# Reordering a TensorE-bound kernel: tile 10's products, the routing matrix, the front stages and the last store

**Trace summary.** The page is one execution under the profiler, slowest core; times in us unless marked ns, Lnnn a source line. Parts: engine busy times, 40 slices in busy tenths (PEclk is TensorE's granted clock), DMA queues, the critical chain, the costliest instruction groups (busy, mean ns, idle before and its releaser), DMA issues.

```text
span 182.9 us, 4032 instructions
## 1 busy us (share of the span) xinstructions
PE 170.9 (93%) x1335; PEld 121.2 (66%) x1335; DVE 129.2 (71%) x315; ACT 71.6 (39%) x165; POOL 63.8 (35%) x93
## 2 busy tenths in 40 slices
PE   6998899998989988999999999999879999899992
PEld 2766564664656765666777676767668778588881
DVE  4599989967575683687979768767454699545941
ACT  0471763472654461663466435653032300022000
POOL 6266803021332508653752842032045623220000
PEclk9999999999999999999999999999999999999999
DMA  3898940689382633875252446253131464523993
GB/s 108 290 292 200 274 142 7 218 225 341 124 271 72 233 122 87 284 192 182 81 181 72 106 153 164 64 142 82 43 128 35 125 219 122 182 104 137 371 350 114
DMA packets 25548, 30.36 MB, mean 166 GB/s; under 512 B 7448, under 2 KB 16536, under 8 KB 25528
## 3 DMA queue, kind: packets, MB, share of 16 engines
q1 hardware_dynamic: 21728, 20.05, 34.5%
q0 software_dynamic: 3328, 9.96, 18.1%
q10 hardware_dynamic: 472, 0.09, 0.3%
HBM read 19.34 MB, written 6.55 MB: 142 GB/s over the span
## 4 chain that ended last, share of the span: by engine, by line
PE 70%; DVE 11%; DMA 5%; issue 4%; ACT 4%; SPq 3%; POOL 1%; POOLq 0%; ACTq 0%; DVEq 0%
PE ps_all L1211 17%; PE ps_all L1160 7%; PE ps_all L1116 5%; PE ps_all L1062 5%; PE ps_all L1127 4%; PE ps_all L1185 4%; PE ps_all L1164 3%; PE ps_all L1215 3%; PE ps_all L1183 3%; DMA x_all<-in_L_cond_lora_B_w 3%; DMA WT<-L_dram,idx_l 3%; PE ps_all L1352 2%; PE ps_all L1043 2%; PE ps_all L1138 2%; DVE x_all L586 2%
## 5 line engine op out<-in xcount | busy, mean ns | idle before, releaser
L1211 PE MATMUL ps_all<-G,xT_all 128*128 128x512 f32 x192 | 52.3, 407 | 0.0
L1211 PEld LDWEIGHTS ps_all<-G,xT_all 128*128 128x128 f32 x192 | 34.1, 189 | 10.4 <-issue 4.6
L340 POOL DMA_INDIRECT wsel<-in_L_cond_W_sess,idx_w x16 | 16.2, 1015 | 51.9 <-PE ps_all L1116 41.3
L586 DVE TENSOR_TENSOR xT_all<-ps_all,xT_all 128x512 fp32r<-128x512 f32 (+2 forms) x37 | 18.8, 508 | 13.8 <-ACT xT_all L410 13.1
L476 ACT ACTIVATE gel<-ps_all,bsess 128x256 f32<-128x256 f32 x64 | 25.1, 476 | 4.1 <-PE ps_all L1116 4.0
L352 POOL DMA_INDIRECT lz<-L_z_dram,idx_l x16 | 15.7, 981 | 26.9 <-PE ps_all L1198 25.4
L410 ACT ACTIVATE xT_all<-ps_all 128x512 fp32r<-128x512 f32 (+1 forms) x36 | 16.2, 454 | 15.3 <-PE ps_all L1198 8.8
L1160 PE MATMUL ps_all<-W,cT 128*128 128x512 f16 x64 | 21.2, 381 | 0.9 <-DVE x_all L586 0.9
L586 DVE TENSOR_TENSOR x_all<-x_all,ps_all 128x512 f32<-128x512 f32 x23 | 14.7, 683 | 10.2 <-PE ps_all L1352 8.3
L361 POOL DMA_INDIRECT WT<-L_dram,idx_l x16 | 15.7, 980 | 16.3 <-PE ps_all L1215 13.0
L410 ACT ACTIVATE f<-ps_all 128x512 f16<-128x512 f32 x16 | 9.5, 597 | 21.9 <-PE ps_all L1160 21.9
(11 more groups left out here) (184 smaller groups left out, 266.7 us busy)
## 6 DMA issues: line engine op xcount, KB each, us to landing
out<-x_all SPq DMA_DIRECT2D x16, 256.0 KB, 2.7
x_all<-in_x SPq DMA_DIRECT2D x3, 1024.0 KB, 8.2
az<-AT SPq DMA_DIRECT2D x44, 64.0 KB
L_dram<-xT_all SPq DMA_DIRECT2D x4, 512.0 KB, 4.4
Wbs<-AT SPq DMA_DIRECT2D x20, 64.0 KB
x_all<-in_L_ffn_W SPq DMA_DIRECT2D x2, 512.0 KB, 4.8
x_all<-in_L_cond_base_weight SPq DMA_DIRECT2D x4, 256.0 KB, 6.8
x_all<-in_L_cond_lora_B_w SPq DMA_DIRECT2D x4, 256.0 KB, 6.7
```

What stands on the lines that cost most here:

```text
L340: nc.gpsimd.indirect_dma_start(wsel[:, u, :], None, W_sess.rearrange("s c h -> (s c) h"), bass.IndirectOffsetOnAxis(idx_w[:, t:t + 1], 0)) ...
L586: return nc.vector.tensor_tensor(o, a, bb_, op)
L1211: mm(dst, xT_all[:, t, a * KC + j, :], G[:, c, j, :], start=i == 0, stop=False, skip_group_check=True)
```

**Timings so far.**

- time, median of 3 runs (lowest to highest): 184.45 us (184.35 to 184.71)
- profiled execution: time, span: 184.65 us, 182.9 us
- TensorE (PE) busy: 170.9 us, 93%
- VectorE (DVE) busy: 129.2 us, 71%
- ScalarE (ACT) busy: 71.6 us, 39%
- GpSimd (POOL) busy: 63.8 us, 35%
- granted TensorE clock, mean: 0.999
- one output store, issue to landing: 2.7 us

**Task.**

```python
# layer 1: per-session two-step projection, time mask, 4-bit dequantized product
h = gelu(einsum('bct,bch->bht', x * cmask, W_sess[ids]) + b_sess[ids])       # h = 64
c = (einsum('bht,hs->bst', h, W2) + b2) * tmask
f = c.astype(float16) @ dequantize(qweight, qzeros, scales) + bias
x = x + f                                                                    # "x1"
# layer 2: base product with per-row-group LoRA, then a routed low-rank FFN
y = x @ base_weight.T + base_bias + (x @ A_lora[ids2].T) @ B_lora[ids2].T
H, z = y @ W.T + b, y @ A                                                    # rank 32
Hs, d = H[:, 1::2, :8], z[:, 1::2] @ LiMEs.T
logits = 0.5 * Hs / max(abs(Hs)) + 0.5 * d / max(abs(d))                     # maxima over the whole input
probs = softmax(logits); mask = sigmoid((probs - second_largest(probs)) / 0.5)
w = normalize(probs * mask)
x = x + H + (z * (repeat(w, 2) @ LiMEs)) @ Bmat * 0.5
```

**Modification.** Eight products of tile 10 run before the last f and x1 products, and ten of tile 11 before the routing's transpose; tile 12 is redistributed around the z transposes. BD, the routing matrix, is built in the loop, and the addition of cz to the last columns of zall stands behind the routing weights. The last tile is added and stored in halves, the second half through ScalarE's queue. In front, Rz is built ahead of the zero points, the first gelu follows the first of four copies, x1's transposes of tile 0 stand ahead of c's of tile 2, Bmat's split stands later, two warm-up products are gone, and three products of tile 0 stand ahead of `hidden(6)`. Two of the L stores and the row for crow are issued by GpSimd in place of SyncE, with a semaphore for each store.

```diff
@@ -118,7 +118,7 @@
         lA_raw = x_all[:, 12:16, :]
         gel_flat = gel[:, :, :].rearrange("p j t -> p (j t)")
         scale16, zero16 = c16[:, 1, :], bias16[:, :]
-        qz_nib = gel_flat[:, D:2 * D].bitcast(I32).rearrange("p (e m) -> p e m", e=8)
+        qz_nib = gel_flat[:, 0:D].bitcast(I32).rearrange("p (e m) -> p e m", e=8)
         bbS = xT_part(8, 0, KC * P).rearrange("p (j n) -> p j n", j=KC)
         L_st = xT_part(9, 0, 4 * D).rearrange("p (m s n) -> p m s n", m=2, s=2)
         f32r_row = xT_part(9, 4 * D, D)
@@ -176,7 +176,7 @@
         names_dma = ["ids", "w2", "bsess_in", "W0", "W1", "fA", "li", "q", "qz", "sc", "bias", "lA", "Wb0", "Wb1", "Wb2", "Wb3", "bb",
                      "crow_in", "bz_in", "Bm", "lrow", "x0", "x1", "x2", "x3", "x4"] + [f"lB{m}" for m in range(KC)]
         dma = {n: sem("dma_" + n) for n in names_dma}
-        s_L_st = [sem("L_stored0"), sem("L_stored1")]
+        s_L_st = [sem(f"L_stored{m}") for m in range(KC)]
         s_Lz_st = sem("L_z_stored")
         s_const, s_masks, s_hmask, s_rowsel, s_blk, s_bbz = (sem(n) for n in (
             "const_ready", "masks_ready", "hmask_ready", "rowsel_ready", "blk_ready", "bbS_zeroed"))
@@ -266,7 +266,7 @@
             def store_L(m):
                 sp.wait_ge(s_Llo, m + 1)
                 sp.dma_start(L_dram[m * P:(m + 1) * P, :].rearrange("p (s n) -> p s n", s=2),
-                             L_st[:, m % 2, :, :].bitcast(F32)).then_inc(s_L_st[m % 2], 16)
+                             L_st[:, m % 2, :, :].bitcast(F32)).then_inc(s_L_st[m], 16)
 
             def fetch_az(t):
                 if t >= NAZ:
@@ -286,19 +286,16 @@
             load_x("x4", 12, 16)
             fetch_az(1)
             fetch_az(2)
-            sp.wait_ge(s_Bm_split, 1)
-            sp.dma_start(crow[3 * R32:P, :], row(b).to_broadcast([R32, D])).then_inc(dma["crow_in"], 16)
-            store_L(2)
-            store_L(3)
             for t in range(NAZ, NT):
                 fetch_az(t)
 
             for t in FINISH:
                 sp.wait_ge(s_fin, finished[t])
-                sp.dma_start(out_rows[t * P:(t + 1) * P, :], x_all[:, t, :]).then_inc(s_out, 16)
-            for m in range(2):
-                sp.wait_ge(s_L_st[m], 16 * KC // 2)
-            sp.wait_ge(s_out, 16 * NT)
+                cols = slice(0, TH if t == FINISH[-1] else D)
+                sp.dma_start(out_rows[t * P:(t + 1) * P, cols], x_all[:, t, cols]).then_inc(s_out, 16)
+            for m in range(KC):
+                sp.wait_ge(s_L_st[m], 16)
+            sp.wait_ge(s_out, 16 * (NT + 1))
 
         @block.gpsimd
         def _(pool):
@@ -375,18 +372,34 @@
             nc.gpsimd.tensor_tensor(rowsum[:, 0:2], rowsel[:, 0:4:2], rowsel[:, 1:4:2], ALU.add)
             nc.gpsimd.tensor_tensor(rowsum[:, 2:3], rowsel[:, 0:1], rowsel[:, 2:3], ALU.add).then_inc(s_rowsel, 1)
 
+            def store_L(m):
+                pool.wait_ge(s_Llo, m + 1)
+                pool.dma_start(L_dram[m * P:(m + 1) * P, :].rearrange("p (s n) -> p s n", s=2),
+                               L_st[:, m % 2, :, :].bitcast(F32)).then_inc(s_L_st[m], 16)
+
             for n in range(NT + 4):
                 if n + NW < NT:
                     gather_w(n + NW)
+                if n == 4:
+                    store_L(2)
+                    pool.wait_ge(s_Bm_split, 1)
+                    pool.dma_start(crow[3 * R32:P, :], row(b).to_broadcast([R32, D])).then_inc(dma["crow_in"], 16)
+                if n == 5:
+                    store_L(3)
                 if 1 <= n and NW <= n + 3 < NT:
                     mask_w(n + 3)
                 if n == 4:
                     pool.wait_ge(s_Lz_st, 16)
+                if n == NT:
+                    pool.wait_ge(s_hid, NT)
+                    link(nc.gpsimd.memset(blk, 1.0))
+                    band(blk, [[-NE, NT], [0, NE]], NE)
+                    pool.sem_inc(s_blk, 1)
                 if n >= 4:
                     gather_lz(n - 4)
                 if n == S_MAIN:
-                    for m in range(2):
-                        pool.wait_ge(s_L_st[m], 16 * KC // 2)
+                    for m in range(KC):
+                        pool.wait_ge(s_L_st[m], 16)
                     pool.wait_ge(s_crowp, 1)
                     gather_L(0)
                     gather_L(1)
@@ -395,10 +408,6 @@
                     gather_L(3)
                 if n >= S_MAIN + 3 and (n - S_MAIN) % 2 == 1:
                     gather_L((n - S_MAIN - 1) // 2 + 3)
-            pool.wait_ge(s_hid, NT)
-            link(nc.gpsimd.memset(blk, 1.0))
-            band(blk, [[-NE, NT], [0, NE]], NE)
-            pool.sem_inc(s_blk, 1)
             nc.gpsimd.memset(zp[:, :, 3, 4:R32], 0.0).then_inc(s_zones, 1)
             nc.gpsimd.memset(zp[:, :, 3, 0:4], 1.0).then_inc(s_zones, 1)
             for t in range((NT + 3 - S_MAIN - 1) // 2 + 4, NT):
@@ -442,7 +451,7 @@
             def L_hi(m):
                 act.wait_ge(s_Lp, m + 1)
                 if m >= 2:
-                    act.wait_ge(s_L_st[m % 2], 16)
+                    act.wait_ge(s_L_st[m - 2], 16)
                 copy(L_st[:, m % 2, 0, :], ps_7[:, :]).then_inc(s_Lhi, 1)
 
             def A_hi(k):
@@ -469,10 +478,11 @@
                 if t == 0:
                     act.wait_ge(s_bs, 1)
                     act.wait_ge(s_idp, 1)
-                    act.wait_ge(s_z16, 1)
                 else:
                     act.wait_ge(s_cond, t)
                 for j in GELU:
+                    if t == 0 and j == 0:
+                        act.wait_ge(s_z16, 1)
                     nc.scalar.activation(gel[:, j, :], ps[j][:, 0:TH], ACT.Gelu,
                                          bias=bsess[:, BT * t + j:BT * t + j + 1]).then_inc(s_gelu, 1)
 
@@ -501,8 +511,8 @@
                 if t == 8:
                     act.wait_ge(s_crowp, 1)
                 if t == 9:
-                    for m in range(2):
-                        act.wait_ge(s_L_st[m], 16 * KC // 2)
+                    for m in range(KC):
+                        act.wait_ge(s_L_st[m], 16)
                     act.wait_ge(s_bst, 1)
                 if t == 12:
                     act.wait_ge(s_Lp, KC)
@@ -517,9 +527,10 @@
             WT_hi(3)
             Wb_hi(2)
             Wb_hi(3)
-            for m in range(KC):
+            lB_hi(0)
+            gelu(0)
+            for m in range(1, KC):
                 lB_hi(m)
-            gelu(0)
             for k in range(KC):
                 G_hi(k)
             gelu(1)
@@ -571,6 +582,8 @@
             for q in range(4):
                 act.wait_ge(s_zTp, q + 1)
                 copy(zT[:, 4 * q:4 * q + 4, :].rearrange("p t c -> p (t c)"), ps[5 + q % 2][:, :]).then_inc(s_zTs, 1)
+            act.wait_ge(s_fin, NT + 1)
+            act.dma_start(out_rows[FINISH[-1] * P:, TH:D], x_all[:, FINISH[-1], TH:D]).then_inc(s_out, 16)
 
         @block.vector
         def _(dve):
@@ -795,16 +808,16 @@
             Wb_lo(3)
             dve.wait_ge(dma["q"], 16)
             link(ts_(q_i, q_i, q_shift[:, 0:1], None, ALU.logical_shift_right))
-            dve.wait_ge(s_qz, 8)
-            nc.vector.tensor_copy(zero16.rearrange("p (m e) -> p e m", e=8), qz_nib).then_inc(s_z16, 1)
-            dve.wait_ge(s_z16, 1)
-            dve.wait_ge(dma["sc"], 16)
             dve.wait_ge(s_WTlo, KC)
             nc.vector.memset(Rz[:, :, NZ:ZW], 0.0)
             nc.vector.tensor_copy(Rz[:, :, 2 * NE:NZ], fA[:, :, :])
             dve.wait_ge(s_D2p, 1)
             nc.vector.tensor_copy(Rz[:, :, 0:NE], banks[:, 0:KC, 0:NE])
             nc.vector.tensor_copy(Rz[:, :, NE:2 * NE], d2.rearrange("p (j e) -> p j e", e=NE)).then_inc(s_Rz, 1)
+            dve.wait_ge(s_qz, 8)
+            nc.vector.tensor_copy(zero16.rearrange("p (m e) -> p e m", e=8), qz_nib).then_inc(s_z16, 1)
+            dve.wait_ge(s_z16, 1)
+            dve.wait_ge(dma["sc"], 16)
             link(unpack(0))
             link(unpack(1))
             time_mask(0)
@@ -838,12 +851,12 @@
             cT_copy(2)
             make_x1(1)
             x_lo(0)
-            split_Bmat()
             L_lo(2)
             make_c(3)
             time_mask(4)
             f_bias(2)
             make_x1(2)
+            split_Bmat()
             x_lo(1)
             cT_copy(3)
             L_lo(3)
@@ -892,6 +905,12 @@
                     make_x1(n - 1)
                 if n + 1 < NT:
                     time_mask(n + 1)
+                if n == NT + 2:
+                    dve.wait_ge(dma["lrow"], 16)
+                    dve.wait_ge(s_blk, 1)
+                    dve.wait_ge(s_cond, NT)
+                    link(tt(BD.rearrange("p (t r) -> p t r", t=NT), blk[:, :, 0:1].to_broadcast([P, NT, R32]),
+                            lrow[:, :].unsqueeze(1).to_broadcast([P, NT, R32]), ALU.mult))
 
             dve.wait_ge(s_zc, NT)
             link(tt(zall[:, :, 0:2 * NE], zall[:, :, 0:2 * NE], cz[:, 0:2 * NE].unsqueeze(1).to_broadcast([P, NT, 2 * NE]), ALU.add))
```

(41 more changed lines are left out.)

**Outcome.** Faster: a run takes 2.8% less time than it did.

The changed kernel takes 179.24 us (median of 4 runs, 179.10 to 179.92) against 184.47 us, a ratio of 0.972 with a 95% interval of 0.9693 to 0.9747: 5.2 us faster. The forecast was 179.9 us, with a range of 178.3 to 181.9. The profiled execution took 179.24 us.

The account below looks back on a forecast made before the run. The prediction took TensorE, busy for 93% of the span, to bound the kernel. Its terms 2.5 (end) + 0.3 (halves) + 0.9 (c waits) + 0.9 (Rz, gelu, warm-up) = 4.6 us took 184.45 to 179.9 us, range 178.3 to 181.9.

Parts of the forecast that it names:

- The end: Tiles 10 and 11 fill two x1 waits and the routing wait: 0.9 + 1.0 + 0.8 = 2.7 us counted, 2.5 kept.
- The routing chain leaves VectorE only partly: Routing matrix and added constant hid waits for an exp and a matmul; reason for keeping 2.5 of 2.7 us.
- The c waits: In front, x1 transposes fill one wait for c and Bmat's split leaves the other's path: 0.9 of 1.1 us.
- Rz, the gelu and the warm-up products: In front, 1.4 us of waits for Rz and gelu, plus two warm-up products fewer: 0.9 us kept, VectorE being busy.
- Tile 0's products: Three products ahead of hidden(6): given nothing, since TensorE would wait longer for the gather of L rows behind hidden(6).
- The last tile in halves: At the kernel's end, halving the last tile saves perhaps 0.3 us of a store that takes 2.7 us.
- The slower side: GpSimd-issued crow row and L stores land late, holding up tile 0's products, hidden(6) and gathers: about 185.3 us; slower 0.04.
- The sum: Whole kernel: 2.5 + 0.3 + 0.9 + 0.9 = 4.6 us saved, from 184.45 to 179.9 us.

**Why the prediction was right, and where it was not.**

The main cause: TensorE sets the pace of this kernel, and the change filled the places where it stood idle. Its work stayed at 170.4 us, after 170.9, while the span fell from 182.9 to 177.5 us and the time from 184.47 to 179.24 us. The end, from the last tile's routing columns to the last delta product, gave 2.8 us of it, and the front, up to the seventh tile's hidden products, 2.1. The 5.4 us between the two profiled executions (184.65 and 179.24 us) are 5.2 between the medians.

**The end: 2.5 us forecast, 2.78 measured.** The forecast said that eight products of tile 10 would fill the waits of 0.9 and 1.0 us for the last two x1, that ten of tile 11 would then cover the wait for the routing weights, and that less work would be left behind it. The stretch from the last tile's routing columns to the last delta product fell from 35.76 to 32.98 us. With tile 10's products put back alone the two waits returned (0.9 and 1.1 us) and the stretch grew by 1.76 us. With tiles 11 and 12 put back alone TensorE waited 2.10 us for the weights, and the execution at full clock took 181.58 us. So filling an idle place moved the wait to the next one, and it became a gain only because later work was there to cover that too. With the whole end put back the stretch grew by 2.66 us, not by the 4.5 us of its parts (1.76, about 2.3, and 0.43 for the routing chain). I kept 2.5 of the 2.7 us that I counted, and the whole count came.

**The routing chain leaves VectorE only partly: right.** Two operations of 0.69 us, 1.4 us in all, left the chain; it had hidden a wait for a matmul and one for an exp, which now show as 0.65 and 0.45 us, and the weights come 0.43 us sooner after the last tile's columns. With the chain put back alone the stretch grew by 0.43 us. In the changed kernel the two engines meet almost exactly: VectorE has the weights ready at 153.93 us, TensorE takes them at 153.99. The forecast had not worked out how close this would be. The old wait of 0.75 us and the eight products moved away, 1.84 us, leave 2.6 us to cover; ten products are 2.3 us; the shorter chain closes the gap, and with the chain put back TensorE waited 0.27 us.

**The c waits: 0.9 us forecast, 0.96 measured.** The fourth tile's hidden products were 1.20 us early, the fifth's 2.13 (the second figure less the 1.17 us had ahead of the c waits is 0.96).

**Rz, the gelu and the warm-up products: 0.9 us forecast, 1.17 measured, with the wrong limit.** I cut 1.4 us to 0.9 because VectorE was over 90% busy there and might become the next limit. It did not: none of TensorE's waits in the changed kernel's front, past the very first, is for VectorE (four of the other runs show one, of 0.2 to 0.7 us, for the split of the base weight near 10 us, where the kernel before had 0.3). The next limit is the loads. The first hidden products now start 0.09 us behind the landing of the first load of x, at 17.07 us. The first W2 products came 1.58 us sooner, about what the waits for Rz, the gelu and that split had held (0.77, 0.57 and 0.27 us); then 0.4 us went to a wait for the base bias, a load of 2 KB. The chain of waits of the changed kernel has it:

```profile
18.47 6.87 DMA bb_raw<-in_L_cond_base_bias
25.34 0.04 issue
25.38 0.61 PE ps_all L1098 x8
```

Nothing had waited for it before: it landed at 26.18 us, and TensorE came to it at 26.55. That 1.17 us were won and not less is in part the luck of an early load. In the four other traces with this front at full clock the first load of x landed at 17.50 to 17.81 us, and TensorE began the bias products 0.32 to 0.74 us ahead of the kernel before, less than the forecast, and the seventh tile's hidden products 1.30 to 1.63 us ahead, where the changed kernel's own trace has 2.16 and 1.8 was forecast with the c waits.

What held Rz in the kernel before was one operation of VectorE, the cast of the zero points, now behind it:

```profile
16.07 1.33 DVE L799 CAST bias<-gel 128x512 f16<-128x512 int32 x1
...
17.69 0.18 DVE L807 COPY Rz<-ps_all 128x32 f32<-128x32 f32 x1
```

The two warm-up products fewer gave nothing. TensorE began W's sixteen transposes 0.45 us sooner, but all of them stand 0.21 us apart, where the last ones of the kernel before stand 0.12 us apart, at the higher clock; the products behind them started at 9.13 us, before at 9.15. That the missing products kept the clock low is not shown: the trace's record of the full clock begins at 9.17 us here, and at 8.2 to 10.5 us in the other five with two products fewer, at 8.6 and 9.7 us in the two with all.

**Tile 0's products: nothing forecast, nothing measured.** The gather of L rows is a chain behind the seventh tile's hidden products and ends with a transfer of 4.63 us, before of 4.64. TensorE's wait for it grew from 0.34 to 1.09 us. With the three products put back, the hidden products waited 0.69 us and the rows' products started at 74.15 us, within the 73.96 to 74.18 us of three runs at full clock that kept them and changed only the end.

**The last tile in halves: 0.3 us forecast, about 0.15 measured.** From the last delta to the end of the span it is 3.47 us, before 3.62. The forecast took its 0.3 us off a store of 2.7 us, but that is the median of all 16: the last store of 256 KB, with no other beside it, took 2.0 us. Those of 128 KB take 1.7 and 1.8 us, and the second half still waits for both halves' adds, 0.75 us where one add took 0.69. The Trainium skill, "DMA: Bandwidth & Descriptors", section "Anatomy of one DMA", puts a fixed part of about 2 us into each transfer that GpSimd issues; these were issued by SyncE and ScalarE. That a half costs far more than half the time agrees with a large fixed part, but 1.7 us for a whole transfer lies below the page's figure. The halves were not tried by themselves.

**What was not forecast: 0.37 us more at the gather.** The L rows' products start 9.16 us after the seventh hidden products, before 9.53, and 9.00 to 9.20 us in all six experiments, those with the front or tile 0's products put back too. The trace shows GpSimd's first gather of that step start 0.88 us after those products end, before 1.24. As it stayed with each of the parts that were put back, it comes from what no run put back, to which the stores and the row for crow moved to GpSimd belong; which of it was not tried, and the cause stays open.

**The slower side did not come.** The forecast's way to a slower kernel, for whose 185.3 us it gave no working, was that the stores and the row for crow, issued by GpSimd, would land late and hold up tile 0's products. GpSimd issued the row for crow at 52.8 us, and it landed 3.8 us later; tile 0's products, which need it, ran at 63.4 us without a wait.

The sum, 4.6 us, was about 0.8 us short of the 5.4 between the profiled executions, by the end (0.3), the front (0.3) and the gather (0.4), less the halves (0.15), and 0.6 short of the 5.2 between the medians.

**What to carry to other kernels.**

Idle time of the bounding engine that is filled with later work pays only if the next wait for another engine can be covered too: count the work left between the two, and look at when the other engine is ready (here 153.93 us against 153.99). Parts of such a change can't be priced one by one, as each undone alone cost more than its share (4.5 us against 2.66). An operation taken out of a chain is worth its time less the wait that it hid (0.43 us of 1.4 here). Before the next limit is put down to a busy engine, the loads that land just in time are to be looked at: here the first load of x and the bias held the front, and VectorE did not. A duration taken from a median of many transfers need not be that of the one at the end (2.7 against 2.0 us).

**What the runs showed of the hardware.**

In the one trace with tiles 11 and 12 put back (187.32 us, mean granted clock 0.982), TensorE's two waits of about 2 us, for the base bias and for the routing weights, were each followed by a lower clock. Its timeline around the first, and its stretches behind both (us: length; busy us and instructions of PE, PEld, DVE, ACT, POOL; granted clock; DMA share, GB/s):

```profile
27.74 0.61 PE L1098 MATMUL ps_all<-Rz,bb_raw 128*1 128x64 f32 x8 [1.95 <-DMA bb_raw<-in_L_cond_base_bias]
...
29.71 1.06 PE L1059 MATMUL ps_all<-x_all,Rz 128*64 128x512 f32 x1
...
30.57 1.06 PE L1059 MATMUL ps_all<-x_all,Rz 128*64 128x512 f32 x1
```

```profile
28.00:33.00 5.00, 5.00 (x25) 1.79 (x23) 4.20 (x9) 0.00 (x0) 0.13 (x1) 0.66 0.03 7
...
158.00:160.10 2.10, 2.02 (x6) 1.30 (x7) 1.01 (x3) 0.00 (x0) 0.00 (x0) 0.75 0.82 291
160.10:164.00 3.90, 3.90 (x13) 2.71 (x12) 2.52 (x9) 0.00 (x0) 0.00 (x0) 0.70 0.17 64
164.00:168.00 4.00, 4.00 (x25) 3.42 (x24) 0.23 (x1) 1.79 (x3) 0.94 (x1) 1.00 0.31 111
```

Behind the first, the granted clock was 0.66 over 5 us, and the pairs of products stand 0.86 us apart, 0.43 in the changed kernel: the lower of the two levels, 1.2 GHz in place of 2.4. Behind the 2.10 us wait for the routing weights the granted clock was 0.75 and then 0.70, and the work from there to the last delta took 24.04 us, against 22.38 with the whole end put back, in the same order. That is 1.66 us more. The Trainium skill, "TensorE: Matmul & The Clock Gate", Part 1, gives TensorE's idle state half of the full clock; the trace agrees in the level, with 0.86 us against 0.43. Waits of up to 1.3 us, in the kernel before and in the runs with tile 10, the front or the whole end put back, were followed by no such fall. The falls themselves were traced in one execution only. Two others of the same kernel had a mean granted clock of 0.991 and took 183.06 and 183.84 us, against 181.58 us at 1.000, but no trace shows where they lost it.

The load of the 2 KB base bias held up TensorE in the changed kernel and in five of the six experiments, for 0.4 to 1.9 us, and in the changed kernel it took 6.87 us in the chain; in the run with the front put back 8.79 us. Its size said nothing of when it would land: in all eight traces it landed 0.16 to 0.44 us behind a load of x of 512 KB that SyncE had issued 0.55 us ahead of it. The two were not tried in the other order.
